# Self-attention on eight cores: the second image pair's values tile by tile in the scores' banks, and output copies moved to VectorE

## The chip, the cores and the metric

The kernel runs on the 8 cores of one Trainium2 chip. Each core works on 4 of the 32 images, alone, with no communication. The time of a run is that of the slowest core in device microseconds (us). Five engines matter here: TensorE (PE, whose weight loads are listed apart as PEld), VectorE (DVE), ScalarE (ACT), GpSimd (POOL) and SyncE (SP), which only issues DMAs. Each has a queue of its own that runs in program order and waits on semaphores.

## The reference

The input `x` is 32 images of 56x56 positions with 64 channels. Two layers follow each other:

```python
# layer 1: 3x3 depthwise convolution with the middle tap left out, plus x
y = conv(x, kernel * mask) + x
# layer 2: self-attention over the 3136 positions of an image
f = y @ kernel_f          # keys,    64 -> 8
g = y @ kernel_g          # queries, 64 -> 8
h = y @ kernel_h          # values,  64 -> 64
beta = softmax(g @ f.T)   # 3136 x 3136
out = gamma * (beta @ h) + y
```

All of it is float32. For each image the values `h` are one 3136x64 matrix, which the product with `beta` needs as its stationary operand.

## The kernel before, in words

**Tiling.** The 4 images of a core are two pairs. The two images of a pair share the 128 partitions: channels of the first on partitions 0 to 63, of the second on 64 to 127. The 3136 positions of a pair are 7 blocks of 448 queries (`BP`), so the kernel has 14 blocks `a`, 0 to 6 for the first pair and 7 to 13 for the second. On the side of the keys the positions are 24 full tiles of 128 and a rest of 64: 25 units `m` of a block. Unit `u = 25 a + m`.

**One unit.** TensorE makes the scores of a tile of keys against the block's 448 queries, one product for each image in bfloat16 (`scores`, L564). The two products use only 51 rows each, at rows 0 and 64 of the array, and write two banks of `s_ps`, which has two such pairs of banks, taken by turns (`u % 2`). A bank holds 512 columns, of which the scores use 448; the last 64 are spare (`extra_of`). ScalarE takes the exponential of both banks into a slot of `p` (`exponential`, L728; 10 slots). TensorE multiplies the slot with the values of the tile in float32 and sums into the block's output bank (`weighted`, L591; each image on 64 columns of the array; L586 for the rest). VectorE and GpSimd add up the slots for the softmax's denominators (L1010, L1148).

**The order on TensorE.** `pair(u)` issues scores of units u+2 and u+3, then the weighted products of u and u+1, then what `beside` puts there. ScalarE goes through its units one after another, and the small steps stand behind a given exponential.

**Steps of a block.** `steps_at(a)` gives the unit at which each step stands. In blocks 1 to 7 the next pair is prepared, one of its blocks `B = a + 6` per block: GpSimd makes the convolution of B (L1128, L1133); at unit 2 TensorE makes keys, queries and values of B (`features`, L494) into the bank that the output of block a-1 has just left, so it waits for `o_copied`; at unit 5 ScalarE copies the values to `h` (`keep_values`, L788) and VectorE splits keys and queries into bfloat16 parts (`split`, L896 to L923), having waited for the values' copy too, since both are in one bank. Three of the four tiles of a block carry 160 columns (32 of keys and queries, 128 of values), the last only the 32. What is missing of the values, a tile in each odd block and the rest in the last, is made at unit 14 by `extra` (L506, L513) in the spare columns and copied by `keep_extra` (L794). Denominators of block a-1 are made at unit 9 (L604; at unit 4 in blocks 8 to 13), the sample for the softmax's shift at unit 12 (L531).

**The block's output.** When the last weighted product of block a is done (L586), ScalarE copies the bank to `o` times gamma, with a sum over the row (`keep_o`, L740), behind the exponential of unit 1 of block a+1. On TensorE `features` at unit 2, or the denominators, wait for that copy. GpSimd forms the output from `o` later (L1155, L1159).

Of the kernel before, what the change touches and what calls it, by code (L numbers as in the profile page):

```python
# [39 lines left out]
BLOCKS = 7  # L40
# [40 lines left out]
FIRST_IN_BANKS = 18  # L81
EXTRA_AT = 14
EARLY_EXTRA = {1: 1, 8: 3, 12: 5, 16: 6}
# [179 lines left out]

def made_fg(made):
    return made.rearrange("p (g n) -> p g n", n=FG)[:, 0:FGH * (NT - 1) // FG + 1:FGH // FG, :]
# [6 lines left out]
def extra_in(a, m):  # L272


    if a == 0:
        return EARLY_EXTRA.get(m)
    B = a + BLOCKS - 1
    return B if m == EXTRA_AT and BLOCKS <= B < ALL and has_extra(B % BLOCKS) else None

# [67 lines left out]
def attention(nc, mem, ins, out, first):  # L347


    with ExitStack() as ctx:  # L350
# [5 lines left out]
                       "sampled max_read shifted g_turned queries_kept queries_sent features_sent scores_done exp_done pv_done dve_sums pool_sums o_copied den_done "  # L356
                       "den_kept den_out den_in rden_out rden_in inverted scaled out_made summed checked half_scaled half_made judged counted extra_done extra_kept out_stored_0 out_stored_1")
        block = ctx.enter_context(nc.Block())
# [106 lines left out]
        def _(pe):  # L465
# [14 lines left out]
            def features(B, made):  # L480


                c = B % BLOCKS
                pe.wait_ge(*y_made(s, B))
                if B == 0:
                    pe.wait_ge(s["w_loaded"], 16)
                if B < BLOCKS:

                    after(pe, s["h_kept"], B - 1)
                    after(pe, s["stacked"], 2 * (B - 1))  # L490
                for t, first in enumerate(feature_tiles(c)):
                    col = B * BP + first
                    cols = FGH if t < NT - 1 else FG
                    mm = pe.matmul(made[:, t * FGH:t * FGH + cols], mem.y[:, col:col + KT], mem.w[:, 0:cols],  # L494
                                   start=True, stop=True)
                mm.then_inc(s["features_done"], 1)

            def extra(B, u):
# [9 lines left out]
                else:  # L508
                    col = (B + 1) * BP - LEFT
                    for i in range(2):  # L510
                        for k in range(2):
                            w = L0 + 2 * CH * i + CH * k
                            mm = pe.matmul(to[LEFT * i:LEFT * i + LEFT, k, :], mem.y[:, col:col + LEFT],  # L513
                                           mem.w[:, w:w + CH], start=True, stop=True)
                mm.then_inc(s["extra_done"], 1)

# [23 lines left out]
            def scores(u):  # L540
# [27 lines left out]
            def weighted(u):  # L568
                a, m = divmod(u, UNITS)
                q = a // BLOCKS  # L570
                if first and a % BLOCKS == 0:
                    pe.wait_ge(s["h_kept"], q * BLOCKS + chunk_of(m) + 1)
                    after(pe, s["extra_kept"], extras_until(q * BLOCKS + chunk_of(m) - (chunk_of(m) == BLOCKS - 1 and m < FULL)))
                if m == 0 and a:
# [139 lines left out]
        def _(act):  # L714
# [68 lines left out]
            def keep_values(B, made):  # L783
# [60 lines left out]
            for u in range(done, total_units):  # L844
                a, m = divmod(u, UNITS)
                exponential(u)
                if a >= 1 and m == 1:
                    keep_o(a - 1)
                elif step_at(a, "keep_values", m):
                    keep_values(prepared_in(a), mem.prep_of(a))  # L850
                elif first and (a, m) == (2, 20):
                    keep_ends(BLOCKS)
                elif first and (a, m) == (BLOCKS, 20):
                    keep_ends(LAST)
                if first and extra_in(a, m) is not None:
                    keep_extra(extra_in(a, m), u)
            keep_o(LAST)
            if first:
# [11 lines left out]
        def _(dve):  # L870
# [15 lines left out]
            def split(B, made, steps):  # L886

                fg = made_fg(made).rearrange("p t (i k d) -> p t i k d", i=2, k=2)  # L890
                stack = mem.stack[:, B % STACKS, :, :, :]
# [94 lines left out]
            def add_up(a, m):  # L986
# [24 lines left out]
                if a == LAST and m == join_at(a):  # L1011
                    add_pool_sum(a, acc)

            def keep_denominators(a):

# [313 lines left out]
```

## Time and profile before

| | before |
|---|---|
| median of 3 runs | 474.42 us (474.14 to 474.82) |
| profiled execution, its own time | 474.72 us |
| its span, slowest core | 472.7 us (cores 467.2 to 472.7) |
| TensorE busy | 448.9 us, 95% |
| VectorE busy | 365.9 us, 77% |
| ScalarE busy | 338.3 us, 72% |
| GpSimd busy | 325.8 us, 69% |
| chain that ended last | TensorE 84%, ScalarE 5%, VectorE 4% |

Busy time is the sum of what an engine's instructions took. The chain is what the last instruction depended on, followed back through the whole span. The span is measured from the first to the last instruction of a core; 2.0 us of the profiled execution's time lie around it.

### The profile page before, as it was taken

What the parts mean: (1) busy time and instruction counts of PE and PEld (TensorE: products, weight loads), DVE (VectorE), ACT (ScalarE), POOL (GpSimd) and SP (SyncE); (2) the same over time, 40 slices, a digit from 0 to 9 for tenths busy, and PEclk for the clock granted to TensorE, in tenths of its full rate; (3) what the DMA queues carried; (4) which work ended last, traced back from release to release, by engine and by line L of the source; (5) the groups of instructions that cost most, each with busy time, mean ns of one, the idle gap of its engine ahead of it and who ended that gap; (6) DMA issues with size and microseconds to landing.
All of it is one profiled execution on the core that took longest, in us unless ns stands there. A gap on an engine that the chain in (4) does not pass through costs nothing.

```text
span 472.6 us, 7354 instructions; the slowest of 8 cores (467.2 to 472.7 us)
## 1 busy us (share of the span) xinstructions
PE 448.9 (95%) x2432; PEld 150.5 (32%) x2432; DVE 365.9 (77%) x503; ACT 338.3 (72%) x453; POOL 325.8 (69%) x253
## 2 busy tenths in 40 slices
PE   7897989999999999999999999999999999999991
PEld 3534342323323233233332332322322233222230
DVE  5747959998798897998979878776777677786683
ACT  4567667677687776777777778777877778777762
POOL 4865999889968969799697242674656657556761
PEclk9989989999999999999999999999999999999997
DMA  8200000011020020200202011010100101010010
GB/s 224 87 1 2 1 0 1 0 38 35 10 60 2 12 59 2 48 23 11 60 1 49 22 31 39 12 24 18 32 19 12 39 3 29 22 26 25 1 41 24
DMA packets 22973, 13.50 MB, mean 29 GB/s; under 512 B 18170, under 2 KB 22676, under 8 KB 22804
## 3 DMA queue, kind: packets, MB, share of 16 engines
q1 hardware_dynamic: 22932, 12.99, 10.2%
q8 instruction: 21, 0.34, 0.3%
q14 instruction: 20, 0.16, 0.1%
HBM read 6.69 MB, written 3.30 MB: 21 GB/s over the span
## 4 chain that ended last, share of the span: by engine, by line
PE 84%; ACT 5%; DVE 4%; issue 3%; POOL 2%; DMA 1%; SPq 0%; ACTq 0%; DVEq 0%; POOLq 0%
PE turn_ps L591 54%; PE s_ps L564 16%; ACT p L728 3%; PE turn_ps L586 3%; PE turn_ps L604 2%; PE turn_ps L494 2%; PE acc_ps L475 2%; POOL y L1133 2%; PE turn_ps L475 1%; POOL tap_out L1128 1%; PE turn_ps L531 1%; PE s_ps L558 1%; DVE y L883 1%; PE acc_ps L494 1%; PE turn_ps L342 1%
## 5 line engine op out<-in xcount | busy, mean ns | idle before, releaser
L728 ACT ACTIVATE p<-s_ps 128x896 f32<-128x896 f32 x336 | 292.2, 916 | 90.3 <-PE s_ps L564 89.3
L591 PE MATMUL turn_ps<-p,h 128*64 128x448 f32 x1344 | 293.7, 554 | 0.0
L1010 DVE TENSOR_TENSOR acc_ps<-acc_ps,p 128x896 f32<-128x896 f32 x202 | 221.9, 1098 | 42.0 <-ACT p L728 31.7
L1148 POOL TENSOR_TENSOR acc_pool<-acc_pool,p 128x896 f32<-128x896 f32 x57 | 119.3, 2093 | 49.2 <-ACT p L728 48.3
L591 PEld LDWEIGHTS turn_ps<-p,h 128*64 128x64 f32 x1344 | 80.2, 136 | 129.6 <-issue 127.6
L564 PE MATMUL s_ps<-fg 51*128 51x448 bf16 x672 | 99.2, 355 | 4.5 <-ACT p L728 3.7
L1133 POOL TENSOR_TENSOR y<-y,tap_out 128x448 f32<-128x448 f32 x70 | 87.7, 1253 | 13.5 <-ACT tap_out L750 7.2
L564 PEld LDWEIGHTS s_ps<-fg 51*128 51x128 bf16 x672 | 24.5, 93 | 117.9 <-ACT p L728 82.3
L1148 POOL TENSOR_TENSOR acc_pool<-p 128x896 f32<-128x896 f32 x13 | 27.3, 2100 | 36.5 <-ACT p L728 35.1
L1128 POOL TENSOR_SCALAR tap_out<-x,taps 128x448 f32<-128x448 f32 x60 | 48.0, 800 | 0.0
L1155 POOL TENSOR_TENSOR scaled<-o,rden 128x448 f32<-128x448 f32 x13 | 14.8, 1138 | 24.0 <-DMA rden<-rden_hop 24.0
L930 DVE TENSOR_REDUCE smax<-turn_ps 128x8 f32<-128x512 f32 x14 | 9.7, 691 | 18.7 <-PE turn_ps L531 18.3
L1010 DVE TENSOR_TENSOR acc_ps<-p 128x896 f32<-128x896 f32 x13 | 15.1, 1161 | 7.0 <-ACT p L728 6.3
L947 DVE TENSOR_TENSOR acc_ps<-acc_ps,p_left 64x448 f32<-64x448 f32 x26 | 16.5, 634 | 1.8
L1133 POOL TENSOR_TENSOR y<-x,tap_out 128x448 f32<-128x448 f32 x10 | 11.2, 1121 | 8.2 <-ACT tap_out L750 7.5
L1159 POOL TENSOR_TENSOR out_block<-scaled,y 128x448 f32<-128x448 f32 x13 | 14.8, 1135 | 1.7
L750 ACT ACTIVATE tap_out<-x,taps 128x448 f32<-128x448 f32 x20 | 12.5, 664 | 3.3 <-DMA x<-in_x 3.3
L984 DVE TENSOR_TENSOR total<-acc_ps,acc_pool 128x896 f32<-128x896 f32 x12 | 13.1, 1092 | 1.6
L586 PE MATMUL turn_ps<-p_left,h 128*128 128x448 f32 x28 | 14.3, 591 | 0.0
L896 DVE CAST stack<-acc_ps 128x192 bf16<-128x192 f32 (+1 forms) x28 | 7.7, 317 | 7.4 <-ACT h L788 7.1
L604 PE MATMUL turn_ps<-total,ones 128*64 128x448 f32 x56 | 13.0, 543 | 0.0
L740 ACT ACTIVATE o<-turn_ps,gamma 128x448 f32<-128x448 f32 x14 | 8.9, 633 | 5.7 <-PE turn_ps L586 5.7
(98 smaller groups left out, 243.5 us busy)
## 6 DMA issues: line engine op xcount, KB each, us to landing
rden<-rden_hop SPq DMA_DIRECT2D x26, 112.0 KB, 2.8
out<-out_block SPq DMA_DIRECT2D x13, 224.0 KB, 2.1
x<-in_x SPq DMA_DIRECT2D x1, 1682.0 KB, 10.1
x<-in_x SPq DMA_DIRECT2D x6, 232.0 KB, 6.4
fg<-stack SPq DMA_TRANSPOSE x52, 2.4
den_hop<-den SPq DMA_DIRECT2D x26, 1.8 KB
x<-in_x SPq DMA_DIRECT2D x1, 290.0 KB, 3.4
out<-out_block SPq DMA_DIRECT2D x2, 112.0 KB, 1.7
```

The costliest lines, as they stand in the source:

```text
L564: mm = pe.matmul(mem.s_ps[:, u % 2, i, 0:BP], mem.fg[rows, 0, col:col + KT], g[rows, :], start=True, stop=True)
L586: pe.matmul(mem.o_of(a)[:, 0:BP], mem.h[:, q, m, :], mem.p_left[:, :], start=False, stop=True)\
L591: mm = pe.matmul(mem.o_of(a)[ch, 0:BP], mem.h[:, q, m, ch], mem.p[:, (a * FULL + m) % SLOTS, i, :], start=(m == 0), stop=False)
L604: mm = pe.matmul(mem.den_of(a)[CH * i:CH * i + CH, 0:BP], mem.ones[:, :], mem.total[:, i, :], start=(a < LAST), stop=True)
L728: act.activation(mem.p[:, n % SLOTS, :, :], mem.s_ps[:, u % 2, :, 0:BP], ACT.Exp)\
L947: dve.tensor_tensor(total[rows, i, 0:BP], total[rows, i, 0:BP], mem.p_left[rows, :], ALU.add)\
L1010: dve.tensor_tensor(to, before, tile, ALU.add).then_inc(s["dve_sums"], 1)
L1128: pool.tensor_scalar(tap, tap_view(mem, B, r, c), mem.taps[:, 3 * r + c:3 * r + c + 1], 0.0, ALU.mult, ALU.add).then_inc(s["products"], 1)
L1133: pool.tensor_tensor(y, y if k else tap_view(mem, B, 1, 1), tap, ALU.add).then_inc(s["conv_pool"], 1)
L1148: pool.tensor_tensor(mem.acc_pool[:, :, :], before, tile, ALU.add).then_inc(s["pool_sums"], 1)
L1155: pool.tensor_tensor(mem.scaled[:, :], mem.o[:, a % 2, :], mem.rden[:, :], ALU.mult)\
L1159: pool.tensor_tensor(mem.out_block[:, a % 2, :], mem.scaled[:, :], mem.y[:, block_cols(a)], ALU.add)\
```

## The change

Five things differ.

1. For the second pair (B from 7 on) `features` makes only keys and queries: four tiles of 32 columns, side by side, and `made_fg` reads them so. `keep_values` is no longer called for the second pair, and `split` no longer waits for its copy.
2. The values of the second pair are made by `values(t, u)`, one tile of keys at a time, in the spare columns of unit u. `VALUES_AT` names the units: up to four in each of blocks 1 to 7, with no tile at the fourth where the block has only three. A full tile is two products, each with the 64 rows of its own image and 64 columns, so at rows 0 and 64 of the array; before, an extra tile was two products with all 128 rows, with zeros in the weights for the other image. The rest of 64 positions is made as before. The three extras of blocks 8, 10 and 12 and the rest's place in `extra_in` go.
3. ScalarE copies each tile behind its unit's exponential (`keep_tile`), 25 copies of 128x128. The scores of the unit after next wait for that copy, as they did for an extra.
4. `keep_o` for blocks 1 to 12 moves from ScalarE to VectorE, as one instruction with the row sum, behind the last additions of the block. Blocks 0 and 13 stay on ScalarE.
5. The weighted products of block 7 wait for the copies of the tiles one by one.

```diff
-EXTRA_AT = 14
+VALUES_AT = [(7, 9, 11, 13), (8, 10, 12, 14)]
...
-        return {"features": 2, "keep_values": 5, "split": 5, "denominators": 9,
+        return {"features": 2, "split": 5, "denominators": 9,
...
+def values_in(a, m):
+    c = a - 1
+    if not 0 <= c < BLOCKS or m not in VALUES_AT[a % 2]:
+        return None
+    t = tiles_until(c - 1) + VALUES_AT[a % 2].index(m)
+    return t if t < tiles_until(c) else None
...
-                    cols = FGH if t < NT - 1 else FG
-                    mm = pe.matmul(made[:, t * FGH:t * FGH + cols], mem.y[:, col:col + KT], mem.w[:, 0:cols],
+                    step = FGH if B < BLOCKS else FG
+                    cols = step if t < NT - 1 else FG
+                    mm = pe.matmul(made[:, t * step:t * step + cols], mem.y[:, col:col + KT], mem.w[:, 0:cols],
...
+            def values(t, u):
+                to = mem.extra_of(u)
+                pe.wait_ge(*y_made(s, BLOCKS + chunk_of(t)))
+                if t < FULL:
+                    col = POS + t * KT
                     for i in range(2):
+                        rows = slice(CH * i, CH * i + CH)
+                        mm = pe.matmul(to[:, i, :], mem.y[rows, col:col + KT], mem.w[rows, H0 + CH * i:H0 + CH * (i + 1)],
+                                       start=True, stop=True)
+                else:
+                    mm = left_values(PAIRS * POS - LEFT, to)
+                mm.then_inc(s["values_done"], 1)
...
+                if first and u >= 2 and values_in(*divmod(u - 2, UNITS)) is not None:
+                    pe.wait_ge(s["values_kept"], values_in(*divmod(u - 2, UNITS)) + 1)
+                if first and values_in(a, m) is not None:
+                    values(values_in(a, m), u)
...
+            def keep_tile(t, u):
+                act.wait_ge(s["values_done"], t + 1)
+                act.copy(mem.h[:, 1, t, :].rearrange("p (i n) -> p i n", i=2), mem.extra_of(u)).then_inc(s["values_kept"], 1)
...
-                if a >= 1 and m == 1:
-                    keep_o(a - 1)
-                elif step_at(a, "keep_values", m):
-                    keep_values(prepared_in(a), mem.prep_of(a))
+                if a == 1 and m == 1:
+                    keep_o(0)
...
-                    dve.wait_ge(s["h_kept"], B + 1)
+                    dve.wait_ge(s["h_kept"], min(B + 1, BLOCKS))
...
+            def keep_o(a):
+                dve.wait_ge(s["pv_done"], (a + 1) * UNITS)
+                after(dve, s["scaled"], a - 1)
+                if first:
+                    dve.tensor_scalar(mem.o[:, a % 2, :], mem.o_of(a)[:, 0:BP], mem.gamma[:, :], None, ALU.mult, ALU.add,
+                                      accum_out=mem.sums[:, ALL + a:ALL + a + 1]).then_inc(s["o_copied"], 1)
...
                 add_up(a, m)
+                if m == FULL and 0 < a < LAST:
+                    keep_o(a)
```

The queue of TensorE in block 2, before: scores (L564), weighted products (L591) and the denominators (L604), and then the extra tile (L506) ahead of a pair's scores.

```order
L604 MATMUL turn_ps<-total,ones 64x448 [waits first_dve_sums,first_o_copied,first_stacked]
L604 MATMUL turn_ps<-total,ones 64x448
L564 MATMUL s_ps<-fg 128x448 [waits first_exp_done]
L564 MATMUL s_ps<-fg 128x448
L564 MATMUL s_ps<-fg 128x448 [waits first_exp_done]
L564 MATMUL s_ps<-fg 128x448
L591 MATMUL turn_ps<-p,h 64x448 [waits first_exp_done]
L591 MATMUL turn_ps<-p,h 64x448
L591 MATMUL turn_ps<-p,h 64x448 [waits first_exp_done]
L591 MATMUL turn_ps<-p,h 64x448
L506 MATMUL s_ps<-w,y 128x64 [waits first_exp_done]
L506 MATMUL s_ps<-w,y 128x64
```

The same place now. L599 are the scores, L628 the weighted products, L641 the denominators, L542 the two products of a tile of values.

```order
L599 MATMUL s_ps<-fg 128x448 [waits first_exp_done]
L599 MATMUL s_ps<-fg 128x448
L542 MATMUL s_ps<-w,y 128x64 [waits first_conv_pool,first_values_kept,first_exp_done]
L542 MATMUL s_ps<-w,y 128x64
L599 MATMUL s_ps<-fg 128x448 x2
L628 MATMUL turn_ps<-p,h 64x448 [waits first_exp_done]
L628 MATMUL turn_ps<-p,h 64x448
L628 MATMUL turn_ps<-p,h 64x448 [waits first_exp_done]
L628 MATMUL turn_ps<-p,h 64x448
L641 MATMUL turn_ps<-total,ones 64x448 [waits first_dve_sums,first_o_copied,first_stacked]
L641 MATMUL turn_ps<-total,ones 64x448
```

A tile of values now stands between the first and the second scores of a pair; before, an extra stood ahead of both.

The queue of VectorE where block 2 ends, before: the last additions into the total (L984), the first of the next block (L1010), and the split (L908, L896).

```order
L947 TENSOR_TENSOR acc_ps<-acc_ps,p_left 64x448
L984 TENSOR_TENSOR total<-acc_ps,acc_pool 128x896 [waits first_dve_sums,first_pool_sums,first_den_done]
L1010 TENSOR_TENSOR acc_ps<-p 128x2x448 [waits first_dve_sums,first_exp_done]
L1010 TENSOR_TENSOR acc_ps<-acc_ps,p 128x2x448 [waits first_dve_sums,first_exp_done] x2
L908 MEMSET stack 128x8x3 [waits first_g_turned,first_turned,first_queries_sent,first_h_kept,first_features_done]
```

The same place now, with the output's copy (L1062); L1026 is the total, L1052 the additions, L950 the head of the split.

```order
L989 TENSOR_TENSOR acc_ps<-acc_ps,p_left 64x448
L1026 TENSOR_TENSOR total<-acc_ps,acc_pool 128x896 [waits first_dve_sums,first_pool_sums,first_den_done]
L1062 TENSOR_SCALAR o,sums<-turn_ps,gamma 128x448 [waits first_scaled,first_pv_done]
L1052 TENSOR_TENSOR acc_ps<-p 128x2x448 [waits first_dve_sums,first_exp_done]
L1052 TENSOR_TENSOR acc_ps<-acc_ps,p 128x2x448 [waits first_dve_sums,first_exp_done] x2
L950 MEMSET stack 128x8x3 [waits first_g_turned,first_turned,first_queries_sent,first_h_kept,first_features_done]
```

One instruction is added on VectorE, ahead of the next block's additions.

## Rows read from the trace of the kernel before

**Rows 1.** The page: busy times, and the chain that ended last, by engine and line.

```profile
PE 448.9 (95%) x2432; PEld 150.5 (32%) x2432; DVE 365.9 (77%) x503; ACT 338.3 (72%) x453; POOL 325.8 (69%) x253
PE 84%; ACT 5%; DVE 4%; issue 3%; POOL 2%; DMA 1%; SPq 0%; ACTq 0%; DVEq 0%; POOLq 0%
```

**Rows 2.** Windows, blocks 4 and 11: length; PE, PEld, DVE, ACT, POOL; clock, DMA.

```profile
170.00:200.10 30.10, 30.10 (x171) 10.01 (x167) 24.64 (x35) 22.39 (x29) 25.57 (x23) 1.00 0.12 29
376.40:404.90 28.50, 28.07 (x155) 8.18 (x157) 21.16 (x25) 21.75 (x27) 16.87 (x9) 1.00 0.07 16
```

**Rows 3.** Timeline, engine PE, a plain pair in block 2: start, duration, instructions merged.

```profile
119.22 0.55 PE L564 MATMUL s_ps<-fg 51*128 51x448 bf16 x4
119.70 1.72 PE L591 MATMUL turn_ps<-p,h 128*64 128x448 f32 x8
```

**Rows 4.** Timeline, engine PE, the end of block 4 and start of block 5.

```profile
199.12 1.02 PE L586 MATMUL turn_ps<-p_left,h 128*128 128x448 f32 x2
...
200.97 0.36 PE L564 MATMUL s_ps<-fg 51*128 51x448 bf16 x2
201.76 0.36 PE L564 MATMUL s_ps<-fg 51*128 51x448 bf16 x2 [0.43 <-ACT p L728]
...
203.71 1.22 PE L494 MATMUL turn_ps<-w,y 128*128 128x160 f32 x8
204.87 0.55 PE L564 MATMUL s_ps<-fg 51*128 51x448 bf16 x4
```

**Rows 5.** Timeline, engine ACT, the same place.

```profile
200.18 0.63 ACT L740 ACTIVATE o<-turn_ps,gamma 128x448 f32<-128x448 f32 x1 [0.22 <-PE turn_ps L586]
200.71 0.19 ACT L740 ACTIVATION_READ_ACCUMULATOR o<-turn_ps,gamma 128x1 f32 x1
200.80 2.52 ACT L728 ACTIVATE p<-s_ps 128x896 f32<-128x896 f32 x3
```

**Rows 6.** Waits of engine PE: who waited for whom, total, times, longest.

```profile
PE s_ps L564 <- ACT p L728: 3.7, 10, 0.5
```

**Rows 7.** Timeline, engine PE, where block 2 has begun, and block 3 behind its features.

```profile
111.48 0.72 PE L564 MATMUL s_ps<-fg 51*128 51x448 bf16 x4
...
146.85 0.79 PE L564 MATMUL s_ps<-fg 51*128 51x448 bf16 x4
```

**Rows 8.** Timeline, engine PE, an extra tile in block 2, and the rest in block 7.

```profile
124.25 0.66 PE L506 MATMUL s_ps<-w,y 128*128 128x64 f32 x4
124.83 0.55 PE L564 MATMUL s_ps<-fg 51*128 51x448 bf16 x4
...
275.04 0.46 PE L513 MATMUL s_ps<-w,y 128*64 128x64 f32 x8
275.43 0.36 PE L564 MATMUL s_ps<-fg 51*128 51x448 bf16 x2
275.72 0.60 PE L591 MATMUL turn_ps<-p,h 128*64 128x448 f32 x2
```

**Rows 9.** Timeline, engine PEld, the weight loads of the scores of one pair.

```profile
119.22 0.14 PEld L564 LDWEIGHTS s_ps<-fg 51*128 51x128 bf16 x4 [0.70 <-ACT p L728]
```

**Rows 10.** Timeline, engine PE, bfloat16 sample ahead of float32 features, early in the kernel.

```profile
18.48 0.40 PE L531 MATMUL turn_ps<-f_sample,fg 128*128 128x128 bf16 x4
18.72 1.18 PE L494 MATMUL acc_ps<-w,y 128*128 128x160 f32 x8
```

**Rows 11.** Timeline, engine DVE, the totals where blocks 4 and 6 end.

```profile
201.41 1.09 DVE L984 TENSOR_TENSOR total<-acc_ps,acc_pool 128x896 f32<-128x896 f32 x1
...
261.71 1.09 DVE L984 TENSOR_TENSOR total<-acc_ps,acc_pool 128x896 f32<-128x896 f32 x1
```

**Rows 12.** Groups by form, DVE and ACT: busy, mean ns of one, idle before and releaser.

```profile
L1018 DVE COPY den<-turn_ps 128x448 f32<-128x448 f32 x13 | 8.0, 618 | 3.3 <-PE turn_ps L604 3.3
L794 ACT COPY h<-s_ps 128x128 f32<-128x128 f32 x8 | 2.1, 263 | 0.0
```

**Rows 13.** Timeline, engine PE, the features of block 7.

```profile
263.95 1.22 PE L494 MATMUL turn_ps<-w,y 128*128 128x160 f32 x8
```

More of the change, by code:

```diff
@@ L261, in den_of, with made_fg @@
         return self.prep_of(min(a + 1, LAST))
-def made_fg(made):
+def made_fg(B, made):
+    if B >= BLOCKS:
+        return made[:, 0:NT * FG].rearrange("p (t n) -> p t n", n=FG)
     return made.rearrange("p (g n) -> p g n", n=FG)[:, 0:FGH * (NT - 1) // FG + 1:FGH // FG, :]
@@ L272, in extra_in @@
 def extra_in(a, m):
[L275 to L278, printed above, removed]
+    return EARLY_EXTRA.get(m) if a == 0 else None
+def values_in(a, m):
[4 more added lines that the diff above has]
+    return t if t < tiles_until(c) else None
 def after(eng, sem, count):
@@ L356, in attention @@
                        "sampled max_read shifted g_turned queries_kept queries_sent features_sent scores_done exp_done pv_done dve_sums pool_sums o_copied den_done "
[L357 removed]
+                       "den_kept den_out den_in rden_out rden_in inverted scaled out_made summed checked half_scaled half_made judged counted extra_done extra_kept values_done values_kept out_stored_0 out_stored_1")
         block = ctx.enter_context(nc.Block())
@@ L508, in extra, with left_values @@
                 else:
-                    col = (B + 1) * BP - LEFT
-                    for i in range(2):
[L511 to L515, printed above, removed]
+                    mm = left_values((B + 1) * BP - LEFT, to)
+                mm.then_inc(s["extra_done"], 1)
+            def left_values(col, to):
+                for i in range(2):
+                    for k in range(2):
+                        w = L0 + 2 * CH * i + CH * k
+                        mm = pe.matmul(to[LEFT * i:LEFT * i + LEFT, k, :], mem.y[:, col:col + LEFT],
+                                       mem.w[:, w:w + CH], start=True, stop=True)
+                return mm
+            def values(t, u):
[3 more added lines that the diff above has]
+                    col = POS + t * KT
+                    for i in range(2):
+                        rows = slice(CH * i, CH * i + CH)
[4 more added lines that the diff above has]
+                mm.then_inc(s["values_done"], 1)
             def turn_features(B, bank):
@@ L570, in weighted @@
                 q = a // BLOCKS
-                if first and a % BLOCKS == 0:
-                    pe.wait_ge(s["h_kept"], q * BLOCKS + chunk_of(m) + 1)
-                    after(pe, s["extra_kept"], extras_until(q * BLOCKS + chunk_of(m) - (chunk_of(m) == BLOCKS - 1 and m < FULL)))
+                if first and a == 0:
+                    pe.wait_ge(s["h_kept"], chunk_of(m) + 1)
+                    after(pe, s["extra_kept"], extras_until(chunk_of(m) - (chunk_of(m) == BLOCKS - 1 and m < FULL)))
+                elif first and a == BLOCKS:
+                    pe.wait_ge(s["values_kept"], m + 1)
                 if m == 0 and a:
@@ L856, in _ @@
                     keep_extra(extra_in(a, m), u)
+                if first and values_in(a, m) is not None:
+                    keep_tile(values_in(a, m), u)
             keep_o(LAST)
@@ L886, in split @@
             def split(B, made, steps):
-                fg = made_fg(made).rearrange("p t (i k d) -> p t i k d", i=2, k=2)
+                fg = made_fg(B, made).rearrange("p t (i k d) -> p t i k d", i=2, k=2)
                 stack = mem.stack[:, B % STACKS, :, :, :]
@@ L1012, in add_up @@
                     add_pool_sum(a, acc)
+            def keep_o(a):
[4 more added lines that the diff above has]
+                                      accum_out=mem.sums[:, ALL + a:ALL + a + 1]).then_inc(s["o_copied"], 1)
+                else:
+                    dve.tensor_scalar(mem.o[:, a % 2, :], mem.o_of(a)[:, 0:BP], mem.gamma[:, :], None, ALU.mult)\
+                        .then_inc(s["o_copied"], 1)
             def keep_denominators(a):
```

## The prediction, made before the changed kernel ran

> **What bounds the kernel now.** I read the page first, for the busy times and the chain. TensorE is busy for 95% of the span and makes up 84% of the chain; no other engine is above 77% [rows 1]. Then the windows, one for each block: in block 4 TensorE is busy for 30.1 of 30.1 us, in block 11 for 28.1 of 28.5, at the full clock [rows 2]. So work added to TensorE costs its whole length, work taken from it gives its whole length, and work on the other engines counts only where TensorE waits for it. Third, TensorE's timeline, to see a plain pair: the scores of two units in 0.48 us (119.70 less 119.22), and right behind them eight passes of weighted products, 1.72 us; the reader is to see that nothing stands idle between them [rows 3]. A pair so takes some 2.2 us, in which ScalarE makes two exponentials, 1.7 us by the three that take 2.52 [rows 5].
>
> Last, the places where a group of scores takes longer than 0.48. At the start of block 5 the second scores begin 0.79 us after the first (201.76 less 200.97) where 0.19 is usual, and the row names an exponential as what they waited for [rows 4]. ScalarE's timeline says why: the exponential due there begins at 200.80, behind the output's copy, which could not begin before the last weighted product of block 4 and took 0.63 and 0.19 [rows 5]. This costs 0.60 us. It stands so at the start of every odd block, 1 to 13, seven times; of the 3.7 us of such waits on TensorE, in ten places, they are the greater part [rows 6]. At the start of even blocks (six, 2 to 12) the copy falls elsewhere among the pairs, and the scores' group takes 0.72 instead of 0.55: 0.17 [rows 7]. The copy of the values in blocks 1, 3, 5 and 7 stands between two exponentials in the pair after the features, and the scores take 0.79 instead of 0.55 behind it: 0.24 [rows 7]. In even blocks I saw no such loss.
>
> **What the change takes away.** The output's copies leave ScalarE at the starts of blocks 2 to 13: six odd ones at 0.60 and six even ones at 0.17 make 3.6 and 1.0 us. The copy at the start of block 1 stays. The values' copies give 4 times 0.24, 1.0. Together **5.6 us**, if nothing is late in their place. The three extra tiles on TensorE go: 0.58 each (124.83 less 124.25) [rows 8], 1.7 us. The rest of 64 stood between two scores' pairs before as it does now, so it costs what it did.
>
> **The features.** They keep their eight passes (a float32 product shows as two matmuls) and lose columns: 128 of 160 in six of them. Now they take 1.16 us (204.87 less 203.71) [rows 4]. What a pass with few columns takes I read from the extra tile: four passes of 64 columns take 0.58. Of this 0.10 is the start of an emptied array: scores' pairs that begin so take 0.29 (275.72 less 275.43) [rows 8], one that follows on takes 0.48 less 0.29, that is 0.19 [rows 3]. That leaves 0.12 a pass, and a pass of 32 columns can't be much shorter, since loading 128 columns of weights sets it, not the stream. Eight and a start are 1.06, so the features lose only 0.10 each, 0.7 us in seven blocks. Bounds: nothing, and 0.4 each if the stream set it.
>
> **The tiles of values.** 24 full tiles, each two passes for each image. This is the term that the trace does not show: float32 products on 64 rows. I take three things from rows. The scores' two products run side by side on rows 0 and 64: their four loads are done in 0.14 us [rows 9]. A change from bfloat16 to float32 needs no start: four sample passes begin at 18.48 and the features follow at 18.72, that is 0.06 a pass and nothing more [rows 10]. And a change of the tiles' shape does cost the start of 0.10 [rows 8]. A tile of values has the shape of the scores (64 rows, 128 columns) and stands between two of them. So its first load hides behind the first scores' stream of 0.19, its first pass shows only its 64 columns, some 0.06, and the second a whole pass of 0.12: **0.18 us a tile, 4.3 us in all**. Bounds: 0.12 if both loads hide, 2.9; 0.68 if the images run one after another and shapes have to change too (0.58 and a second start of 0.10), 16.3. I take the low end's neighbour, since rows 3, 9 and 10 are of the very place where it stands.
>
> The Trainium skill (TensorEngine Tiling, Key Properties) says that changing the tiling mode drains the array, and changing only the tile does not; by it a tile between scores costs 0.18, and by a drain at each edge 0.44. The trace agrees with the first half: 0.29 against 0.19 for the scores. The Trainium skill (TensorE: Matmul & The Clock Gate, step-by-step) also says that the time of a weight load goes by its columns and that the rows don't matter. By that rule the halved rows save nothing by themselves, and without the two images side by side a tile would take 0.58 as an extra did.
>
> TensorE's own work so changes by 4.3 less 0.7 less 1.7: **1.9 us more**.
>
> **The copies of the tiles on ScalarE.** 25 copies of 0.26 [rows 12], in the pair's second place, behind the exponential that the next pair's second scores need. In that pair TensorE takes 0.18 longer, and the second scores begin 0.19 after the first; the two exponentials take 1.7 of 2.4 us [rows 3, 5]. I take no wait. If each made the scores 0.1 late it would be 2.4 us.
>
> **The output's copy on VectorE.** It reads 448 columns from the same kind of bank as the copy of the denominators, 0.62 [rows 12]; with the sum it can be what ScalarE took, 0.83 [rows 5]; I take 0.70. VectorE is at 77%, and the twelve copies are 8 us on it. It has finished the total when it comes to the copy, and the last weighted product is over by then, so it does not wait. Behind it are queued the additions and the split, which no longer waits for ScalarE's copy. What is waited for is `o_copied`, by the features. Before block 5 the total ends at 202.50 [rows 11], so the copy ends at 203.20 and is seen at 203.25; TensorE, 0.60 earlier, would begin the features at 203.11 [rows 4]. That is 0.14. Before block 7: total to 262.80 [rows 11], copy seen at 263.55, features due at 263.95 less 0.60, 263.35 [rows 13]: 0.20. Elsewhere there is more room, and in the second pair only the denominators wait, much later. Taken: **0.3 us of new waits**; with 0.83 for the copy it would be 0.6, with 0.62 0.2.
>
> **The sum.** Less 5.6, plus 0.3, plus 1.9 is 3.4 us less. The profiled execution took 474.7 us with 472.7 in its span; the change lies in the span, so 471.3. The median of the runs is 0.3 below that execution: **471.0 us**. Its own range, with 0.12 to 0.25 a tile and the bounds of the small terms, is 469.2 to 472.5.
>
> **Rivals.** *The tile is dear.* Each tile pays more than its hidden price: by a start before and after (0.10 and two passes of 0.12 and 0.10, 0.44), or because the images' passes run in turn (0.06 and three of 0.12, 0.42). The scores behind it are later by as much, and everything waits for TensorE. 24 times 0.43 is 10.3 instead of 4.3: 6.0 more, **477.0 us**, slower. For it: no row shows float32 on half the rows. Against it: rows 9 and 10. It decides from 0.32 us a tile ((5.3 and 2.4) by 24), where gain and cost are even.
>
> *New waits take the place of the old.* The tile's copy makes the second scores late by 0.1, 2.4 us, and the features wait 0.2 more: 2.6, **473.6 us**. For it: a copy of 0.82 made scores late by 0.60 and one of 0.48 by 0.24, so ScalarE's slack in a pair is only some 0.2 to 0.25. Against it: the copy is 0.26, and the tile itself gives 0.18 more room.
>
> *The array hides nearly all of a tile*, 0.12 and less, and the features' stream did set them: 469.3 or below.
>
> **Chances.** Forecast 0.60; the dear tile 0.20; new waits 0.14; the cheap one 0.06. The range goes from 469.0 to 476.7; beyond it lie the upper half of the dear tile and a part of the cheap one. A measurement here tells about 0.2% from no change, so faster means below 473.5 and slower above 475.4. Faster: 0.60, 0.06 and somewhat over half of the new waits, 0.74. Same: 0.08. Slower: 0.18.
>
> **What would show it.** In the timeline: scores, tile, scores with the second scores starting 0.37 us after the first (0.19 and 0.18); 0.62 would be the dear tile. The features in 1.06. At the start of block 5 the two scores 0.19 apart, at block 2 in 0.48. Waits of the features for VectorE of 0.1 to 0.3 us in blocks 5 and 7. The copy on VectorE in 0.6 to 0.8. I am wrong if the tile takes 0.3 or more, if TensorE's waits for ScalarE stay near 3.7 us, or if blocks 8 to 13, where only the output's copies change, don't together lose some 2.3 us (three times 0.60 and three times 0.17).

## The result and the profile after

The changed kernel took 473.48 us in the median of 20 runs; the kernel before, run beside it, 476.05. Of these runs 2 and 3 fell in a slower state of the chip (513 to 551 us) and are left out of the ratio, which is 0.9954, with a 95% interval of 0.9943 to 0.9965, so 2.2 us faster (1.7 to 2.7). The forecast was 3.4 us less, 471.0 against the 474.42 of the runs shown. The time lies in the stated range and the sign is right, but a third of the gain is missing, and set against the 474.42 that I had, the median of 473.48 is only 0.2% lower. The kernel before itself was 1.6 us slower beside the changed kernel than in those first three runs, so the ratio is what counts; applied to 474.42 it gives 472.2.

The page of the changed kernel, to set beside [rows 1]: busy times and the chain.

```profile
span 471.6 us, 7562 instructions; the slowest of 8 cores (467.8 to 471.6 us)
PE 448.1 (95%) x2516; PEld 154.1 (33%) x2516; DVE 376.6 (80%) x527; ACT 331.7 (70%) x443; POOL 324.8 (69%) x253
PE 81%; DVE 9%; issue 4%; POOL 2%; ACT 2%; DMA 1%; SPq 0%; DVEq 0%; ACTq 0%; POOLq 0%
```

ScalarE's share of the chain fell from 5% to 2%, VectorE's rose from 4% to 9%. So one kind of wait went and another came. The waits of TensorE name it, where [rows 6] had 3.7 us on ScalarE:

```profile
PE turn_ps L507 <- DVE o L1062: 2.3, 2, 1.4
PE s_ps L599 <- ACT p L765: 0.9, 3, 0.4
```

L507 are the features, L1062 is the output's copy on VectorE. To see where the time went I cut each core's trace at TensorE's product of the rest (L586 before, L623 after), once per block. This leaves out the start of the kernel, whose length differs from core to core. The rows that bound blocks 1 to 7 and 8 to 13 on the slowest core of the changed kernel:

```profile
78.51 1.02 PE L623 MATMUL turn_ps<-p_left,h 128*128 128x448 f32 x2
290.99 1.02 PE L623 MATMUL turn_ps<-p_left,h 128*128 128x448 f32 x2
458.75 1.02 PE L623 MATMUL turn_ps<-p_left,h 128*128 128x448 f32 x2
```

That is 212.5 and 167.8 us. All cores of each profiled execution:

| us | blocks 1 to 7, mean (least to most) | blocks 8 to 13 |
|---|---|---|
| before | 211.5 (211.4 to 211.7) | 170.1 |
| forecast, from its sum | 210.4 | 167.8 |
| changed | 211.6 (210.6 to 212.7) | 167.8 |
| changed, each block at its shortest | 209.5 | 167.8 |

Blocks 8 to 13, where only the output's copies moved, lost 2.3 us on every core, as forecast. Blocks 1 to 7 gained nothing on average, and no longer agree among the cores. Yet the shortest form of each block, summed, is 2.0 below the kernel before. So the parts worked, and delays of 2.1 us on average took it back.

**What came out as forecast.** TensorE's timeline at a tile of values:

```profile
117.14 0.36 PE L599 MATMUL s_ps<-fg 51*128 51x448 bf16 x2
117.34 0.33 PE L542 MATMUL s_ps<-w,y 64*128 64x64 f32 x4
117.51 0.35 PE L599 MATMUL s_ps<-fg 51*128 51x448 bf16 x2
117.79 1.72 PE L628 MATMUL turn_ps<-p,h 128*64 128x448 f32 x8
```

The second scores begin 0.37 us after the first (117.51 less 117.14), where 0.19 was usual: the tile adds 0.17 to 0.18.

**What did not.** TensorE and VectorE at the end of block 4, the place of [rows 4] and [rows 11]:

```profile
200.45 0.97 PE L628 MATMUL turn_ps<-p,h 128*64 128x448 f32 x4
201.35 0.55 PE L599 MATMUL s_ps<-fg 51*128 51x448 bf16 x4
201.83 1.72 PE L628 MATMUL turn_ps<-p,h 128*64 128x448 f32 x8
204.95 1.08 PE L507 MATMUL turn_ps<-w,y 128*128 128x32 f32 x8 [1.40 <-DVE o L1062]
...
188.32 0.69 DVE L972 TENSOR_REDUCE smax<-turn_ps 128x8 f32<-128x512 f32 x1 [2.10 <-PE turn_ps L562]
189.04 1.83 DVE L975 TENSOR_SCALAR stack<-smax 128x8 bf16<-128x8 f32 x1
190.77 3.50 DVE L1052 TENSOR_TENSOR acc_ps<-acc_ps,p 128x896 f32<-128x896 f32 x3
...
203.21 1.09 DVE L1026 TENSOR_TENSOR total<-acc_ps,acc_pool 128x896 f32<-128x896 f32 x1
204.22 0.68 DVE L1062 TENSOR_SCALAR_CACHE_REDUCE o<-turn_ps,gamma 128x448 f32<-128x448 f32 x1
```

The scores stand together again (0.55 for four, no 0.79), but the features begin 1.47 us late, behind the copy. And the copy is late because of an instruction that nobody would look at: L975, the shift, eight elements on each partition, took 1.83 us. From there to the copy VectorE was never idle. GpSimd at that time:

```profile
188.74 2.09 POOL L1204 TENSOR_TENSOR acc_pool<-acc_pool,p 128x896 f32<-128x896 f32 x1
190.81 0.64 POOL L1184 TENSOR_SCALAR tap_out<-x,taps 128x448 f32<-128x448 f32 x1
```

The shift began 0.30 us behind GpSimd's addition and ended 0.04 behind it (190.87 and 190.83). This is no single case: of the 112 shifts on the eight cores 66 took over 0.3 us, and every one of them ended 0.04 to 0.05 us behind the end of a GpSimd instruction.

**A clock that fell.** On core 2 the same boundary cost more than the wait for the copy. TensorE's rows there, and the window behind the features (length; PE, PEld, DVE, ACT, POOL; clock, DMA):

```profile
200.84 1.08 PE L507 MATMUL turn_ps<-w,y 128*128 128x32 f32 x8 [1.41 <-DVE o L1062]
...
202.34 3.21 PE L628 MATMUL turn_ps<-p,h 128*64 128x448 f32 x8
```

```profile
202.40:205.80 3.40, 3.40 (x12) 0.99 (x12) 3.30 (x6) 1.59 (x2) 3.37 (x3) 0.51 0.00 0
```

For 3.4 us TensorE was granted the lower of its two levels, 1.2 instead of 2.4 GHz, and eight passes took 3.21 us instead of 1.72. Before it fell, TensorE had stood idle for 1.41 us and made the features and a group of scores. The fall cost this core 1.6 us on top of the wait. Core 1 had waited 1.40 us at the same place and kept its clock.

### The profile page after: what moved, and what is told of

It is laid out like the page before. It is cut to its first block, busy times and chain, and to the rows that moved or that the text cites. A ratio compares the mean times of both kernels' runs of the same rounds, so it can differ in the third digit from the quotient of the medians.

```text
span 471.6 us, 7562 instructions; the slowest of 8 cores (467.8 to 471.6 us)
## 1 busy us (share of the span) xinstructions
PE 448.1 (95%) x2516; PEld 154.1 (33%) x2516; DVE 376.6 (80%) x527; ACT 331.7 (70%) x443; POOL 324.8 (69%) x253
## 4 chain that ended last, share of the span: by engine, by line
PE 81%; DVE 9%; issue 4%; POOL 2%; ACT 2%; DMA 1%; SPq 0%; DVEq 0%; ACTq 0%; POOLq 0%
PE turn_ps L628 52%; PE s_ps L599 15%; DVE acc_ps L1052 4%; PE turn_ps L623 2%; PE turn_ps L641 2%; PE turn_ps L507 2%; POOL y L1189 2%; PE acc_ps L487 2%; PE turn_ps L487 1%; DMA x<-in_x 1%; POOL tap_out L1184 1%; PE turn_ps L562 1%; DVE y L925 1%; PE acc_ps L507 1%; PE s_ps L542 1%
## 5 line engine op out<-in xcount | busy, mean ns | idle before, releaser
L628 PE MATMUL turn_ps<-p,h 128*64 128x448 f32 x1344 | 293.7, 554 | 0.0
L1052 DVE TENSOR_TENSOR acc_ps<-acc_ps,p 128x896 f32<-128x896 f32 x202 | 221.8, 1098 | 40.8 <-ACT p L765 30.9
L628 PEld LDWEIGHTS turn_ps<-p,h 128*64 128x64 f32 x1344 | 80.2, 136 | 129.1 <-issue 127.1
L599 PE MATMUL s_ps<-fg 51*128 51x448 bf16 x672 | 100.4, 355 | 1.5 <-ACT p L765 0.9
L1189 POOL TENSOR_TENSOR y<-y,tap_out 128x448 f32<-128x448 f32 x70 | 86.4, 1235 | 13.5 <-ACT tap_out L787 7.2
L599 PEld LDWEIGHTS s_ps<-fg 51*128 51x128 bf16 x672 | 26.6, 97 | 112.5 <-ACT p L765 80.5
L1052 DVE TENSOR_TENSOR acc_ps<-p 128x896 f32<-128x896 f32 x13 | 15.7, 1207 | 0.9 <-ACT p L765 0.5
L1026 DVE TENSOR_TENSOR total<-acc_ps,acc_pool 128x896 f32<-128x896 f32 x12 | 13.1, 1092 | 2.0 <-DVE acc_ps L989 0.5
L623 PE MATMUL turn_ps<-p_left,h 128*128 128x448 f32 x28 | 14.3, 591 | 0.0
L975 DVE TENSOR_SCALAR stack<-smax 128x8 bf16<-128x8 f32 x14 | 13.4, 958 | 0.5
L641 PE MATMUL turn_ps<-total,ones 128*64 128x448 f32 x56 | 13.1, 544 | 0.2 <-DVE stack L965 0.2
```

The costliest lines, as they stand in the source:

```text
L599: mm = pe.matmul(mem.s_ps[:, u % 2, i, 0:BP], mem.fg[rows, 0, col:col + KT], g[rows, :], start=True, stop=True)
L623: pe.matmul(mem.o_of(a)[:, 0:BP], mem.h[:, q, m, :], mem.p_left[:, :], start=False, stop=True)\
L628: mm = pe.matmul(mem.o_of(a)[ch, 0:BP], mem.h[:, q, m, ch], mem.p[:, (a * FULL + m) % SLOTS, i, :], start=(m == 0), stop=False)
L641: mm = pe.matmul(mem.den_of(a)[CH * i:CH * i + CH, 0:BP], mem.ones[:, :], mem.total[:, i, :], start=(a < LAST), stop=True)
L1052: dve.tensor_tensor(to, before, tile, ALU.add).then_inc(s["dve_sums"], 1)
L1189: pool.tensor_tensor(y, y if k else tap_view(mem, B, 1, 1), tap, ALU.add).then_inc(s["conv_pool"], 1)
```

## The experiments

The theory: the shift instruction, which has its input in SBUF, waits for a running GpSimd instruction ("port"). The rivals: VectorE just has too much to do ("load"), or the tiles do harm. `smax` is the shift's input.

**The shift's input in PSUM.** This edit was made to the changed kernel and, in the run after it, to the kernel before:

```diff
+                smax = mem.acc_ps[:, 0, BP:BP + 2 * NT] if B >= 2 else mem.smax[:, :]
-                dve.tensor_reduce(mem.smax[:, :], bank.rearrange("p (n k) -> p n k", k=SAMPLE), AX_X, ALU.max)\
+                dve.tensor_reduce(smax, bank.rearrange("p (n k) -> p n k", k=SAMPLE), AX_X, ALU.max)\
...
-                dve.tensor_scalar(mem.stack[:, B % STACKS, 1, :, SHIFT0], mem.smax[:, :], -1.0, -MARGIN,
+                dve.tensor_scalar(mem.stack[:, B % STACKS, 1, :, SHIFT0], smax, -1.0, -MARGIN,
```

> The changed kernel, with the maxima of the sample (from block 2 on) put in spare columns of a PSUM bank instead of SBUF, so that the small shift instruction on VectorE has no SBUF input. Theory (port): in the changed kernel the shift instruction waits for a running GpSimd addition, up to 1.9 us where 0.19 is its own time; that makes VectorE late at the output's copy and TensorE's features wait for it. Then here the shift takes under 0.3 us in every block and on every core, the features wait at most 0.3 us, blocks 1 to 7 take 209.5 to 210.2 us on every core (211.5 on average before this edit), and the time falls by 1.5 to 2.5 us against the changed kernel: ratio to the kernel before 0.990 to 0.992. Rival (load): VectorE is late because it has 0.76 us more to do per block, whatever the shift takes; then the shift is short but features still wait 0.7 to 1.5 us on most cores, and the ratio stays at 0.995.

Measured: ratio 0.9900 (0.9884 to 0.9916), median 470.77 us. The shift on the slowest core, in the changed kernel and with the edit (least, median and most in ns; the first two of the 14 keep their input in SBUF, and took 392 and 667):

```profile
L975 DVE TENSOR_SCALAR stack<-smax x14: 189/856/1869, 20.9 to 417.0; 128x8 bf16<-128x8 f32 x14
```

```profile
L976 DVE TENSOR_SCALAR stack<-acc_ps x12: 192/195/196, 97.3 to 414.1; 128x8 bf16<-128x8 f32 x12
```

With the edit the shift still begins behind a running GpSimd addition, here 0.27 us, but ends 1.6 us ahead of it:

```profile
156.87 2.10 POOL L1205 TENSOR_TENSOR acc_pool<-acc_pool,p 128x896 f32<-128x896 f32 x1
157.14 0.20 DVE L976 TENSOR_SCALAR stack<-acc_ps 128x8 bf16<-128x8 f32 x1
```

And the same boundary, VectorE and TensorE:

```profile
188.03 0.20 DVE L976 TENSOR_SCALAR stack<-acc_ps 128x8 bf16<-128x8 f32 x1
...
201.57 0.67 DVE L1063 TENSOR_SCALAR_CACHE_REDUCE o<-turn_ps,gamma 128x448 f32<-128x448 f32 x1
...
200.33 0.55 PE L599 MATMUL s_ps<-fg 51*128 51x448 bf16 x4
200.81 1.72 PE L628 MATMUL turn_ps<-p,h 128*64 128x448 f32 x8
202.47 1.08 PE L507 MATMUL turn_ps<-w,y 128*128 128x32 f32 x8
```

The features start right behind the weighted products. Every core takes 209.5 us in blocks 1 to 7, the sum of the shortest blocks, with no wait for the copy left. VectorE has just as many instructions as in the changed kernel, so the load alone does not explain the waits. Port holds; load falls as the cause of the waits, though it is why there is so little room ahead of the copy.

> The kernel before with the same edit of the shift alone. Theory (port): the shift instruction waits for GpSimd here too (0.19 to 2.1 us by core and block), but nothing that bounds the kernel hangs on it, since the output's copy is on ScalarE. So it becomes short and blocks 1 to 7 stay at 211.46 us, the ratio at 0.999 to 1.001. Rival: the shift's wait costs time by itself, through the queries that are turned behind it; then this alone gains 1 to 2 us, ratio 0.996.

Measured: ratio 0.9994 (0.9983 to 1.0006). The shift takes at most 0.20 us from block 1 on, and blocks 1 to 7 stay at 211.5. So the long shift was there before (up to 2.1 us on some cores) and cost nothing, since nothing that TensorE needed hung on it.

**The output's copies alone.** The kernel before with `keep_o` of blocks 1 to 12 on VectorE:

```diff
-                if a >= 1 and m == 1:
-                    keep_o(a - 1)
+                if a == 1 and m == 1:
+                    keep_o(0)
...
                 add_up(a, m)
+                if m == FULL and 0 < a < LAST:
+                    keep_o(a)
```

> The kernel before with one part of the change alone: the output's copies of blocks 1 to 12 on VectorE. Values stay with the features. By the sum of the prediction it gives 3 times 0.60 and 3 times 0.17 us in blocks 1 to 7 and the same in blocks 8 to 13. Blocks 8 to 13: 167.8 (170.1 before). Blocks 1 to 7: 209.1 without new waits. Theory (port): features wait for the copy on cores where the shift was long, 1 to 2 us on average, so 210 to 211, as spread over the cores as in the changed kernel. Rival: the new waits come from the tiles of values, which shift TensorE against VectorE; then all cores have 209.1 to 209.5 here.

Measured: ratio 0.9942 (0.9928 to 0.9956), 2.8 us less; blocks 8 to 13 at 167.8; blocks 1 to 7 at 210.2 on average (209.3 to 211.4), with features up to 1.1 us late. By its time this kernel can't be told from the changed one (0.9954). So the waits come without the tiles too, 1.2 us of them on average, though here only 3 of the 48 shifts of blocks 1 to 6 on the 8 cores took over 1.5 us. In the changed kernel 23 did.

It matters in which block the shift is long. On every core of both kernels the features of blocks 5 and 7 wait as long as the shift in the block ahead takes, less 0.36 us (1.83 gives 1.47, 1.15 gives 0.79), and those of block 3 its time less 0.75. The features of even blocks never wait, and 19 of the 23 shifts over 1.5 us stand ahead of even blocks, where only the denominators are late, by up to 0.9 us.

**The tiles alone.** The changed kernel with those lines undone, the copies back on ScalarE.

> The changed kernel with the output's copies back on ScalarE: the tiles of values alone. By the measured prices (0.17 a tile, features 1.01 instead of 1.16, three extras of 0.59 gone, four scores' delays of 0.24 behind the values' copy gone) TensorE has 24 times 0.17 less 1.0 less 1.8 less 1.0, 0.3 us more in blocks 1 to 7: 211.8 us on every core; blocks 8 to 13 stay at 170.1. No wait of the features for a copy, however long the shift takes. Ratio 1.000 to 1.002. Rival (tiles cause the new waits): blocks 1 to 7 over 213.

Measured: ratio 1.0027 (1.0015 to 1.0038), slower. Blocks 1 to 7: 211.9 on every core but one (212.1), blocks 8 to 13 170.1, no wait for a copy. And 24 of the 48 shifts took over 1.5 us, while before it had been 4. So the tiles, by moving TensorE's sample against GpSimd's additions, make the shift long: in block 3 of the kernel before it began 0.01 us ahead of the addition on six cores and took 0.19, and with the tiles it began 0.25 to 0.28 behind it on all eight and took 1.86 to 1.89. The copy's place makes a long shift matter. Neither does it alone to the full. The blocks account for 0.4 of the 1.3 us in time; I did not find where the rest lies.

**The copy ahead of the total.** The changed kernel, blocks 1 to 6:

```diff
                         add_left(a, mem.acc_ps)
+                        if a < BLOCKS:
+                            keep_o(a)
                         dve.wait_ge(s["den_done"], a)
...
-                if m == FULL and 0 < a < LAST:
+                if m == FULL and BLOCKS <= a < LAST:
                     keep_o(a)
```

> The changed kernel with VectorE's copy of the output standing ahead of the addition into the total instead of behind it in blocks 1 to 6, 1.1 us earlier, the shift as it was. Theory (port): features waited up to 1.5 us, so here they wait at most 0.4 us, while the shift stays at up to 1.9 us and the denominators still wait for the late split on some cores. Blocks 1 to 7: 209.6 to 211 us (211.6 before this edit, 209.47 with the short shift). Ratio 0.992 to 0.994. Rival (the order at the block's end is not what is late): the waits move to the denominators in full, and the ratio stays at 0.995.

Measured: ratio 0.9927 (0.9899 to 0.9955). The interval touches that of the changed kernel, so the traces have to tell. Blocks 1 to 7 take 209.8 on average (209.5 to 210.2); shifts still take up to 2.1 us, 17 of 48 over 1.5; the features wait at most 0.4. Ahead of block 5 a shift of 1.83 us now leaves a wait of 0.37, where it left 1.47: 1.1 us of room before the copy hides most of the same delay.

**The tile's shape and place.** Two edits of the changed kernel:

```diff
-mem.y[rows, col:col + KT], mem.w[rows, H0 + CH * i:H0 + CH * (i + 1)],
+mem.y[:, col:col + KT], mem.w[:, H0 + CH * i:H0 + CH * (i + 1)],
```

> The changed kernel with each tile of values made by all 128 rows, as an extra was before (the weights are zero for the other image), at the same place between two scores. So the shape differs from the scores on both sides. If the tile's low price (0.17 us) comes from the scores' shape and from the two images side by side, it costs here 0.59 and the second scores start anew (0.10): 0.69, the upper bound of the prediction. Blocks 1 to 7 take 24 times 0.52 or 12.5 us more than before this edit, some 222 to 224 us, ratio 1.018 to 1.024. If the array hides a small product of any shape between two scores, it costs 0.2 to 0.3, and the ratio is under 1.004.

Measured, in two executions: ratio 1.0171 (1.0126 to 1.0216). A tile in TensorE's timeline:

```profile
117.28 0.36 PE L599 MATMUL s_ps<-fg 51*128 51x448 bf16 x2
117.57 0.66 PE L542 MATMUL s_ps<-w,y 128*128 128x64 f32 x4
118.16 0.36 PE L599 MATMUL s_ps<-fg 51*128 51x448 bf16 x2
```

The scores take 0.29 instead of 0.20 until the tile begins, and the tile 0.59: the second scores come 0.88 after the first, 0.51 more than in the changed kernel. Blocks 1 to 7 at their shortest are 221.9, 12.4 more or 0.52 a tile, as expected. The time rose by less than I had set (1.018 at the least against 1.0171, though the interval reaches over it): it is held against a changed kernel that has 2 us of delays, most of which vanish here, with no shift over 1.4 us and a mean of 222.2, 0.3 above the shortest blocks.

```diff
-VALUES_AT = [(7, 9, 11, 13), (8, 10, 12, 14)]
+VALUES_AT = [(8, 10, 12, 14), (7, 9, 11, 13)]
```

> The changed kernel with the two rows of the tiles' unit table exchanged, so that each tile stands ahead of both scores of a pair, behind the weighted products, instead of between the scores. The tile then starts on an emptied array and its first load shows: it takes some 0.27 instead of 0.17, 2.4 us in 24 tiles; and both exponentials of the pair begin later by it, which may cost another 0.1 a tile. Blocks 1 to 7 take 2.4 to 5 us more than the changed kernel's 211.6; ratio 1.000 to 1.007. If the place doesn't matter: 0.995.

Measured: ratio 0.9975 (0.9953 to 0.9996).

```profile
116.95 0.44 PE L542 MATMUL s_ps<-w,y 64*128 64x64 f32 x4
117.22 0.55 PE L599 MATMUL s_ps<-fg 51*128 51x448 bf16 x4
```

The tile takes 0.27 (117.22 less 116.95). The shortest blocks sum to 211.3, 1.9 more than in the changed kernel. That is less than the 2.4 expected of the tiles' price, so the later exponentials cost nothing further. The mean is 212.8: features wait here too, and on two cores, behind waits of 1.3 and 0.9 us, the granted clock fell for 3.4 us as it did above. By time alone this kernel and the changed one are not told apart.

**Without tiles.** As the tiles alone were slower, the kernel before with the copies on VectorE and the shift's input in PSUM:

> The kernel before with two edits: the output's copies on VectorE, and the shift reading its maxima from a PSUM bank. No tiles of values: the values stay with the features, three extras, ScalarE's copies of 384 columns. Theory (port): the floor of the copy-alone kernel is reached on every core, since no shift is long: blocks 1 to 7 take 29.95, 30.41, 29.35, 30.03, 29.35, 30.03, 29.93, together 209.05 us, 0.4 less than with the tiles (209.47), blocks 8 to 13 167.76. Ratio 0.989 to 0.990. Rival (the tiles are needed, as ScalarE's copy of the values makes VectorE's split late): some features or denominators still wait, over 209.5, ratio 0.991 or more.

Measured: ratio 0.9904 (0.9866 to 0.9941), blocks 1 to 7 at 209.1 on every core, no wait. And this kernel with one line more:

```diff
-        return {"features": 2, "keep_values": 5, "split": 5, "denominators": 9,
+        return {"features": 2, "keep_values": 5 + a % 2, "split": 5, "denominators": 9,
```

> The kernel before with the output's copies on VectorE, the shift reading from a PSUM bank, and in blocks 1, 3, 5 and 7 ScalarE's copy of the values one unit later (behind the exponential of unit 6 instead of 5). Each of these four copies made the second scores of a pair late by 0.24 us, in even blocks the same copy cost nothing since it stands at the other place in the pair. So I expect 0.24 less in each of the four blocks: 29.71, 29.11, 29.11 and 29.69 or so, together 208.1 us in blocks 1 to 7 (209.06 without it), ratio 0.987 to 0.989. Rival: VectorE's split, which waits for that copy, becomes late and the denominators wait; then 209 or more.

Measured: ratio 0.9888 (0.9862 to 0.9913), median 470.12 us. TensorE and ScalarE where [rows 7] had 0.79 for a group of scores:

```profile
145.74 0.55 PE L564 MATMUL s_ps<-fg 51*128 51x448 bf16 x4
...
144.01 1.73 ACT L728 ACTIVATE p<-s_ps 128x896 f32<-128x896 f32 x2 [1.57 <-PE s_ps L564]
145.62 0.49 ACT L788 COPY h<-turn_ps 128x384 f32<-128x384 f32 x1
```

The copy now stands behind the second exponential of the pair and delays nothing. Blocks 1 to 7: 208.0, three blocks by 0.24 less and block 7 by 0.33.

> The changed kernel with the shift reading from a PSUM bank, timed again beside the kernel without tiles of values: blocks 1 to 7 take 209.47 us on every core, as before; if the tiles cost what the traces say (0.4 us), its time is the same as or 0.1% above the one without tiles, 0.990 of the kernel before.

Measured: ratio 0.9925 (0.9906 to 0.9945), blocks 1 to 7 again 209.5. This is the kernel of the first experiment, which gave 0.9900 (0.9884 to 0.9916) then. The two intervals share 0.9906 to 0.9916. I had expected 0.990 here, so it came out a little higher, and by their times the kernels with and without tiles of values are not told apart; the traces of all cores do it (209.5 against 209.1).

| ratio to before | shift in SBUF | shift in PSUM |
|---|---|---|
| before | 1 | 0.9994 |
| copies on VectorE | 0.9942 | 0.9904 |
| tiles alone | 1.0027 | not run |
| tiles and copies (the change) | 0.9954 | 0.9900, 0.9925 |
| copies, values' copy later | not run | 0.9888 |

The last one is the version that beats both kernels: 1.1% under the kernel before and 0.7% under the changed one (0.9888 against 0.9954). It has none of the tiles. Among the kernels with the shift in PSUM its lead rests on the traces (208.0 us in blocks 1 to 7 against 209.1 and 209.5), as the intervals of their times overlap.

## Why the prediction was wrong

**The bound.** Right: TensorE bounds, and work on the others counts only where it waits.

**The waits taken away.** 5.6 us; right in place and, where the traces show them apart, in size. Blocks 8 to 13 lost 2.3 as said. At block 5 the scores no longer stand apart, and TensorE's waits for exponentials are 0.9 us instead of 3.7, of which the start of block 1, left as it was, is one.

**The features.** 0.10 less each was said; the timeline shows 1.01 us (1.02 by the rounded starts, 205.97 less 204.95) instead of 1.16, so 0.15.

**The tile of values.** The term with no row of its own was right: 0.18 said, 0.17 to 0.18 measured. The full rows (0.59 and a second start of 0.10) and the place ahead of the pair (0.27) show that the price depends on the shape and the place, as the prediction had argued. The Trainium skill's rule (TensorEngine Tiling, Key Properties), that a change of mode drains the array, agrees with both: 0.20 before a tile of the scores' shape, 0.29 before one of another.

**The copy on VectorE.** 0.70 said; 0.68 and a read of 0.08 that overlaps it, so that the next instruction starts 0.71 later (204.93 less 204.22). Right.

**The step that failed** is the one behind it: "Taken: 0.3 us of new waits". It took the end of the total from one core's trace, 202.50 and 262.80, and treated it as fixed against TensorE. What stands between the sample and that end is a chain of VectorE's instructions with no idle time, so every delay in it reaches the copy. One of them, the shift, took 0.41 us at that place on that core, but up to 1.4 on others, and the changed order of TensorE made long shifts frequent (23 of 48 over 1.5 us instead of 4). Measured are 2.1 us of delay on average over the cores (211.6 less 209.5), 1.8 more than the term. The other terms of blocks 1 to 7 came out 0.6 better than summed (209.5 against 210.4 less 0.3), which leaves the 1.2 us that are missing.

Set beside the times without delays, each core's trace says where the 2.1 us stand. 1.3 are waits of the features for the copy. 0.6 are waits of the denominators, for which the rows name VectorE's split (`stack L965`, on five cores); it is late by the same cause, and these waits too are gone with the short shift. The last 0.2 are the 1.6 us of lower clock on core 2, the core that lost most: 3.2 us, half of it wait and half clock.

The trace before did show it. The shift's group had a mean of 0.42 us, where its shortest was 0.19 and its longest 1.04 on the core shown, and core 6 had 2.14 (least, median and most in ns):

```profile
L933 DVE TENSOR_SCALAR stack<-smax x14: 186/254/1042, 20.8 to 417.6; 128x8 bf16<-128x8 f32 x14
L933 DVE TENSOR_SCALAR stack<-smax x14: 188/314/2143, 20.5 to 417.6; 128x8 bf16<-128x8 f32 x14
```

Taken over all eight cores of that trace, the shifts of blocks 2, 4 and 6, less the room of 0.75, 0.36 and 0.36 us measured since, make some 1.1 us of waits on average (an estimate), near what the copies alone showed and almost four times my 0.3. I read the means of the long instructions and the waits of TensorE, and did not ask what a spread of ten times in an instruction of eight elements means for a queue that I was about to put on the critical path.

**The rivals.** The one of new waits named the right kind (the features wait for VectorE longer than thought), but the wrong part of it: it laid most on the tile's copy on ScalarE, which cost nothing that the traces show. Its 473.6 us is the nearest of the forecasts to the 473.48 measured, but that is chance, since the whole session was slower: by the ratio the change brings 474.42 to 472.2, about as far from 473.6 as from my 471.0. The dear tile fell.

**A reading that I missed.** With the waits taken as they should be, the tiles lose in this kernel: by the traces they leave blocks 1 to 7 0.4 us longer (209.5 against 209.1 without them), with the 0.24 that they win behind the values' copy in four blocks already counted. My own sum had it: 1.9 more on TensorE against 1.0. I summed both parts of the change together and did not price them apart.

## What to carry to other kernels

Before an instruction that TensorE waits for is put on another engine, follow that engine's queue back to the last point where it was idle: the slack is the least over all cores, and each instruction on the way counts with its longest duration, not its mean. Here that slack was 0.36 us at the tightest place, and the instruction's own time ranged from 0.19 to 2.14. Where a small instruction's longest time is many times its shortest, look at what the engine beside it was doing; its operand's place may be all that has to be changed. Price each part of a change apart, since a part that loses can hide behind one that wins.

## What the runs showed of the hardware

A VectorE instruction with its input and output in SBUF (128x8, float32 to bfloat16) was held until a running GpSimd addition of 2.09 us had ended: 1.83 us instead of 0.19. With its input in PSUM and the same output it took 0.192 to 0.196 us in all 12 instances, also where it began 0.27 us behind such an addition. The output's copy, which reads PSUM and writes SBUF, took 675 or 676 ns in all 12 blocks:

```profile
L1062 DVE TENSOR_SCALAR_CACHE_REDUCE o<-turn_ps,gamma x12: 675/675/676, 112.8 to 433.1; 128x448 f32<-128x448 f32 x12
```

The Trainium skill (SBUF — State Buffer, Who interferes with whom) says that an instruction like `tensor_scalar` can use the port pair that VectorE shares with GpSimd, that whoever issues first holds it for its whole instruction, and that the form which writes its accumulator does not. The trace agrees: the shift is such an instruction, and its end falls with the end of the addition (190.87 and 190.83). The copy is of the form that writes its accumulator, but it also reads PSUM, so no run here tells which of the two keeps it free.

Three times, once in the changed kernel and twice with the tiles ahead of the pair, the granted clock went to its lower level for 3.4 us right behind features that had waited 0.9 to 1.4 us. Other waits of up to 1.4 us had no such fall, and in the kernels whose features did not wait it never fell in blocks 1 to 7.

A small float32 product on the half rows of each image, between two products of the same shape, cost 0.17 us; the same product with all rows 0.69 there, the two starts included.
